# Scales of ScalarE's activations read from registers in place of SBUF columns

## The edit

Five of the ten scales are loaded once into registers of ScalarE, right behind the waits for them. The exponentials, the scaling of their bias and the evictions of qk, rq, rem and gate take their scale from a register. Their bias, where they have one, stays a column of SBUF. The latent exponentials (line 948) have no scale and stay as they were.

```diff
@@ -862,6 +862,12 @@
             act.dma_start(qkv_bias[:], qkv_b.rearrange("(c p) -> p c", p=P),
                           allow_slow_non_contiguous=True).then_inc(qkvb_in, 16)
 
+            r_exp, r_q, r_rq, r_rem, r_gate = (
+                act.alloc_register(f"r_{name}") for name in ("exp", "q", "rq", "rem", "gate"))
+
+            def load_scale(reg, column):
+                act.reg_load(reg, column[0:1].bitcast(I32))
+
             def copy_a():
 
                 act.wait_ge(a_turned, 1)
@@ -887,10 +893,10 @@
 
                 n = STEPS * g + s + 1
                 after(act, max_done, n)
-                act.activation(ebias[:, s % 2], negm[:, s % 2], ACT.Copy, scale=s_exp).then_inc(ebias_done, 1)
+                act.activation(ebias[:, s % 2], negm[:, s % 2], ACT.Copy, scale=r_exp).then_inc(ebias_done, 1)
                 after(act, ebias_done, n)
                 for h in range(HQ):
-                    ins = act.activation(prob[:, slot(g, s), h, :], prob[:, slot(g, s), h, :], ACT.Exp, scale=s_exp,
+                    ins = act.activation(prob[:, slot(g, s), h, :], prob[:, slot(g, s), h, :], ACT.Exp, scale=r_exp,
                                          bias=ebias[:, s % 2, h:h + 1], accum_out=psums[:, s % 2, h:h + 1])
                 ins.then_inc(exp_done, 1)
 
@@ -919,7 +925,7 @@
                     for u in range(2):
                         f = 2 * n + u
                         ins = act.activation(qk_f[:, n % 2, u, :], ring_bank(g, "qk", n)[:, u * GTOK:u * GTOK + GTOK],
-                                             ACT.Identity, bias=qk_bias[:, f:f + 1], scale=s_q)
+                                             ACT.Identity, bias=qk_bias[:, f:f + 1], scale=r_q)
                     ins.then_inc(qk_out, 1)
 
             def rq(g):
@@ -928,7 +934,7 @@
                     after(act, rq_mm, g + 2)
                     after(act, ls_mm, g + 1)
                     act.activation(rqT[:], ring_bank(g, "rq")[:, 0:GTOK], ACT.Identity, bias=rq_bias[:],
-                                   scale=s_rq).then_inc(rq_out, 1)
+                                   scale=r_rq).then_inc(rq_out, 1)
 
             def carry(g):
                 p = g % 2
@@ -965,7 +971,7 @@
                     for u in range(2):
                         f = 2 * n + u
                         ins = act.activation(rem[:, f, :], ring_bank(g, "rem", n)[:, u * GTOK:u * GTOK + GTOK],
-                                             ACT.Identity, bias=rout_bias[:, f:f + 1], scale=s_rem)
+                                             ACT.Identity, bias=rout_bias[:, f:f + 1], scale=r_rem)
                     ins.then_inc(rem_out, 1)
 
             def local(gg, pp, j):
@@ -982,7 +988,7 @@
                     n = GT_TILES * (g - 1) + j + 1
                     after(act, gate_mm, n)
                     after(act, gate_lo, n - GT_TILES)
-                    act.activation(gate[:, t], ring_bank(g, "gate", j)[:, 0:P], ACT.Tanh, scale=s_gate).then_inc(gate_out, 1)
+                    act.activation(gate[:, t], ring_bank(g, "gate", j)[:, 0:P], ACT.Tanh, scale=r_gate).then_inc(gate_out, 1)
                     after(act, gate_out, n)
                     act.activation(gate_h[:, t], gate[:, t], ACT.Copy, scale=gate_low_up[:]).then_inc(gate_hi, 1)
 
@@ -1022,6 +1028,7 @@
                         act.wait_ge(high_done["qk"], n + 1)
                         scale_in_place(act, "qk", n)
                     act.wait_ge(scales_done, 1)
+                    load_scale(r_exp, s_exp), load_scale(r_q, s_q)
                     qk(g, 0), qk(g, 1), qk(g, 2), qk(g, 3)
                     act.wait_ge(up_done, 2)
                     high_half(act, "rkv"), high_half(act, "rq"), high_half(act, "v")
@@ -1033,6 +1040,7 @@
                         act.activation(wout[:, 0, n * HALF:n * HALF + HALF], w_out[n], ACT.Abs,
                                        accum_out=out_sum[:, n:n + 1]).then_inc(out_sums, 1)
                     act.wait_ge(scales_done, 2)
+                    load_scale(r_rq, s_rq), load_scale(r_rem, s_rem), load_scale(r_gate, s_gate)
                     rq(g)
                     high_half(act, "rout")
                     act.wait_ge(high_done["rout"], 1)
```

## What the kernel has to compute

```python
# per sequence: x is 2048 x 512
x = x + attn(layernorm(x))
x = x + ffn(layernorm(x))

# attn: 16 heads of 32, local window of 128 keys
qkv = x @ qkv_w + qkv_b
scores = where(allowed, (q @ k.T) / sqrt(32), NEG)
local = softmax(scores) @ v
# latent part: 64 pooled tokens, 4 heads of 32
remote = (softmax(masked((x @ rq_w + rq_b) @ rk.T / sqrt(32))) @ rv) @ rout_w + rout_b
gate = sigmoid(local @ gl_w + remote_h @ gr_w)
mixed = gate * local + (1 - gate) * remote_h
out = mixed @ out_w + out_b
# ffn: x @ int4(kernel) + bias + (x @ a) @ b
```

## The kernel as it stood

| | |
|---|---|
| median of 3 runs | 454.37 us (452.94 to 454.77) |
| profiled execution: time and span of the slowest core (5) | 454.4 us |
| spans of the 8 cores | 444.8 to 454.4 us |
| PE busy | 401.3 us (88%), 4234 matmuls |
| DVE busy | 388.6 us (86%) |
| ACT busy | 320.3 us (70%), 992 instructions |
| POOL busy | 291.7 us (64%) |
| chain that ended last | PE 71%, ACT 12%, DVE 9%, issue 4%, DMA 3% |

### Its profile

The page is one execution under the profiler, slowest core; times in us unless marked ns, Lnnn a source line. Parts: engine busy times, 40 slices in busy tenths (PEclk is TensorE's granted clock), DMA queues, the critical chain, the costliest instruction groups (busy, mean ns, idle before and its releaser), DMA issues.

```text
span 454.4 us, 11726 instructions; the slowest of 8 cores (444.8 to 454.4 us)
## 1 busy us (share of the span) xinstructions
PE 401.3 (88%) x4234; PEld 275.5 (61%) x4234; DVE 388.6 (86%) x834; ACT 320.3 (70%) x992; POOL 291.7 (64%) x282
## 2 busy tenths in 40 slices
PE   0384989688988999999999999999999999899785
PEld 0273578357855886578647865786578655645432
DVE  4788959989999999899989998999998869979652
ACT  1454749988996698569856986589748965997411
POOL 3983204654877777577756785668756755846872
PEclk9997688969999999999999999999999999989799
DMA  6978401353025321872246123622343232000201
GB/s 175 289 75 269 111 2 28 78 71 107 13 60 126 108 50 46 150 130 43 53 122 154 40 60 84 175 48 71 83 128 48 71 94 71 2 2 1 92 25 69
DMA packets 45897, 38.95 MB, mean 86 GB/s; under 512 B 29888, under 2 KB 30912, under 8 KB 45840
## 3 DMA queue, kind: packets, MB, share of 16 engines
q1 hardware_dynamic: 43872, 38.03, 34.3%
q0 software_dynamic: 416, 0.17, 0.3%
q10 hardware_dynamic: 1552, 0.01, 0.2%
HBM read 15.64 MB, written 4.19 MB: 44 GB/s over the span
## 4 chain that ended last, share of the span: by engine, by line
PE 71%; ACT 12%; DVE 9%; issue 4%; DMA 3%; POOL 0%; SPq 0%; DVEq 0%; ACTq 0%
PE wide L542 45%; PE ps_loc L588 6%; PE ps_pt L573 6%; ACT prob L893 4%; PE ps_prev L556 3%; DMA stage<-L_attn_qkv_w 3%; PE ps_own L564 2%; PE wide L744 2%; PE wide L668 1%; DVE prob_t L1473 1%; ACT lat_s L948 1%; ACT prob L884 1%; DVE prob L1456 1%; PE wide L691 1%; ACT qk_f L921 1%
## 5 line engine op out<-in xcount | busy, mean ns | idle before, releaser
L893 ACT ACTIVATE prob<-prob,ebias,scales 128x128 f32<-128x128 f32 x256 | 123.3, 483 | 2.1
L1217 POOL TENSOR_TENSOR prob<-prob,pinv 128x512 f32<-128x512 f32 x64 | 66.7, 1042 | 81.6 <-DVE pinv L1465 81.6
L542 PE MATMUL wide<-xT,wqk 128*128 128x256 f16 x768 | 94.7, 283 | 4.3 <-DVE wqk L397 4.1
L542 PEld LDWEIGHTS wide<-xT,wqk 128*128 128x128 f16 x768 | 77.3, 102 | 16.0 <-DVE wqk L397 4.1
L884 ACT ACTIVATE prob<-ps_prev 128x512 f32<-128x512 f32 x60 | 35.3, 588 | 47.7 <-PE ps_prev L559 47.7
L1149 POOL TENSOR_TENSOR qk_s<-qk_f,qk_s 128x512 f16<-128x512 f32 x32 | 38.2, 1194 | 31.8 <-DVE qk_s L1547 31.7
L1456 DVE COPY_PREDICATED prob<-own_mask,ps_own 128x512 f32<-128x512 int32 x64 | 46.8, 731 | 6.5 <-ACT prob L884 4.6
L1472 DVE TENSOR_TENSOR prob_t<-ps_pt,prev_t 128x512 f32<-128x512 f32 x64 | 43.0, 671 | 7.7 <-PE ps_pt L573 7.7
L893 ACT ACTIVATION_READ_ACCUMULATOR prob<-prob,ebias,scales 128x1 f32 x256 | 47.9, 187 | 0.0
L542 PE MATMUL wide<-wffn,yT 128*128 128x512 f16 x192 | 47.6, 402 | 0.0
L1460 DVE TENSOR_REDUCE negm<-prob 128x4 f32<-128x512 f32 x64 | 43.9, 686 | 2.2
(11 more groups left out here) (238 smaller groups left out, 849.4 us busy)
## 6 DMA issues: line engine op xcount, KB each, us to landing
q_st<-qk_s SPq DMA_DIRECT2D x96, 64.0 KB, 2.0
k_st<-qk_s SPq DMA_DIRECT2D x96, 64.0 KB, 2.0
xin<-L_attn_x SPq DMA_DIRECT2D x8, 512.0 KB, 4.7
stage<-L_attn_x SPq DMA_DIRECT2D x8, 512.0 KB, 4.7
y<-stage SPq DMA_DIRECT2D x16, 256.0 KB, 2.1
stage<-L_attn_qkv_w SPq DMA_DIRECT2D x4, 512.0 KB, 10.3
vals<-L_attn_qkv_w SPq DMA_DIRECT2D x1, 1024.0 KB, 17.3
prob_t<-L_attn_rkv_w SPq DMA_DIRECT2D x1, 512.0 KB, 13.2
```

The source lines that it names most:

```text
L542: mm = pe.matmul(outp, lhs(a, k), rhs(b, k), start=(t == 0), stop=(t == len(terms) - 1))
L893: ins = act.activation(prob[:, slot(g, s), h, :], prob[:, slot(g, s), h, :], ACT.Exp, scale=s_exp, bias=ebias[:, s % 2, h:h + 1], accum_ou ...
L1217: pool.tensor_tensor(prob[:, slot(g, s)], prob[:, slot(g, s)], pinv[:, s % 2].unsqueeze(2).to_broadcast([P, HQ, P]), ALU.mult).then_inc(no ...
```

## Measured

Faster: a run takes 0.68% less time than it did.

The changed kernel took 450.78 us (median of 5, 449.48 to 452.28) beside 454.37 us for the kernel before on the same chip: ratio 0.9932, 95% interval 0.9910 to 0.9954. Run once more beside others it took 450.87 us against 453.66, ratio 0.9925 (0.9905 to 0.9945). The profiled execution took 449.2 us, and its cores 444.3 to 449.2 us.

What follows compares the result with a forecast made beforehand. TensorE was taken to bound the middle, ScalarE about 75 to 130 us and the last group. Of 4.4 us on the chain 3.3 were kept, with 0.1 charged for register loads: 451.2 us, range 448.0 to 454.8.

Steps and rivals of the forecast that it cites:

- 4.4 us won on the chain of waits: ScalarE's work on the chain: 2.7 us from line 893, 0.7 from nine bias scalings, about 1.0 from evictions and gates.
- The price of a column: Each scale that leaves SBUF was taken to save 80 ns in its ScalarE activation.
- 34 were foreseen: ScalarE's busy time of 320 us was to fall by some 34 us over 64 steps and the other evictions.
- Reading a register was taken as free: ScalarE's activations were charged nothing for reading a scale from a register, which no profile row shows.
- The route to a slower kernel: Register reads delay each ScalarE activation, say 120 ns against 80: 2 us lost, 456.5 us; slower by over 0.5%: 0.11.
- TensorE sets the pace in the middle: From 320 to 360 us TensorE is busy 40.00 of 40; a shorter ScalarE is worth next to nothing there.
- 3.4 us for the exponentials and their bias scaling: On the chain of waits: 2.7 us from the exponentials of line 893 and 0.7 from nine bias scalings.
- 1.0 for the evictions: On the chain of waits, the evictions of qk and rem and the gates were to give about 1.0 us.
- A quarter goes to VectorE: VectorE, 37.33 busy of 40 in the early stretch, takes over there; three quarters of 4.4 us stay, 3.3 us.

## Afterwards

### Why the prediction was right, and where a term was off

The prediction said 451.2 us, from 4.4 us won on the chain of waits less a quarter that VectorE would take; 450.78 us was measured, 3.6 us less than before. Below, the lead is how much earlier than before VectorE starts a given step's merge of scores, counted from ScalarE's first weight split, as the mean of the 8 cores of one profile. It is 2.9 us at the end.

- **The price of a column.** It was put at 80 ns from neighbouring rows, and measures 92 ns at the exponentials (483 to 391), 86 at the evictions of qk (551 to 465), 89 at the bias scaling (293 to 204) and 83 at the gate's tanh (351 to 268). ScalarE lost 37 us of busy time where 34 were foreseen. The Trainium skill, "ScalarE: Activation LUTs", section "What ACT_TABLE_LOAD costs", gives about 93 ns for each operand that is a pointer to a column. The trace agrees, with 83 to 92 ns.
- **Reading a register was taken as free.** It is: 268 ns with a register as scale, 270 and 265 ns for the same shape with no scale, in the kernels after and before. The route to a slower kernel, 120 ns for each activation's register, is ruled out by that (its sum was also a little high: 9 steps of five instructions at 40 ns more make 1.8 us and 456.2 us, not 456.5). The five loads take 0.28 to 0.47 us each, at 23.9 and at 49.0 us in the profiled core, behind ScalarE's waits for the scales.
- **TensorE sets the pace in the middle, so the gain is worth next to nothing there.** Right: with the registers in the 40 steps of groups 2 to 6 alone the kernel took 454.12 us against 454.63 (ratio 0.9986), with them in the other 24 steps alone 451.71 (ratio 0.9939). From group 2 to group 7 a core took 233.0 to 233.2 us with columns and with registers alike, but for one core of before with 234.6.
- **Which instructions carry it: 3.4 us for the exponentials and their bias scaling, 1.0 for the evictions.** The second term was too small. Registers in the exponentials alone gave 2.4 us, in the evictions alone 1.9 us; by the mean over all cores and runs, 1.2 and 1.3 us. It was worked out from their share of one chain, which ran over the evictions of qk for 3.6 us. But the sooner an eviction of qk is done, the sooner VectorE takes up its tile, for which it waited 2.8 us in all before: with the evictions alone in registers, at a like clock, a core won 0.5 us between its first merge and step 7 of group 0, and five of the eight 0.5 us more at step 5 of group 1. What they win ahead of the first merge is not settled: the lead there was 0.6 us, and two profiles with the same opening differ by as much.
- **A quarter goes to VectorE.** The size came out, the reason only in part. That VectorE holds the lead down fits the trace, though no run tests it: it has 38.80 us busy of 40 between 80 and 120 us, and from step 0 to step 4 of group 1 the lead stands still at 2.48 us. From 371 to 398 us core 5 won next to nothing; before, ScalarE's exponentials had a third of the chain there, with the change they have none of it, but what took over most was TensorE's projections (line 542, 40%) and not VectorE. And the largest loss was not foreseen: the lead is 3.4 us at step 5 of group 1 and 1.7 us at group 2, because TensorE's granted clock fell to its lower level in all 8 cores after a stretch with waits. With two of TensorE's products there computed twice, so that they filled the waits, the clock stayed at 1.00, and the lead was 3.13 us instead of 1.61. The clock had also given: of the 3.4 us, 0.6 went with fewer cores whose clock fell right behind the first merge (five of eight before, one after), and the 0.9 us ahead of that merge move with such falls too. That these gains and losses of the clock nearly cancel was luck, and the sum met the forecast by it.

The main cause of the outcome is shown: each activation with a uniform scale is 83 to 92 ns shorter, and that tells only where ScalarE ends last or hands on what TensorE and VectorE wait for. At a like clock this is 1.0 us between the first merge and step 7 of group 0, 0.9 us at step 5 of group 1 and 0.8 us in the last group, 2.7 of the 2.9 us of lead. The rest is the balance of the clock and of one late core of before: some 1.8 us won (0.9 ahead of the first merge, a part of which may be the shorter evictions', 0.6 behind it, 0.2 in the middle, 0.1 in the last group) against 1.7 us lost by group 2.

What stays open is what sets the clock's fall off. The waits in that stretch are as long before as after (0.72 and 1.32 us against 0.73 and 1.32); before, TensorE has one more, 0.8 us for GpSimd, some 4 us ahead of them. One core of eight fell to the lower clock there in the kernel with registers only in groups 2 to 6, whose instructions up to that point are those of before but for the five register loads. It took 17.79 us from step 5 of group 1 to group 2, where the seven others took 16.3. So the same work may meet a fall or not. That it depends on where in time the waits lie would fit, and is not shown.

### What to carry to other kernels

A scale that is equal in all partitions belongs in a register: it costs a load of 0.3 to 0.5 us once and frees about 90 ns in each activation, so the many short ones gain most (a fifth of a 128x128 exponential, three tenths of a 128x4 scaling). What that is worth is read from the stretches in which the engine ends last, not from its busy time: here 37 us of ScalarE gave 3.6. A gain of a few us is as large as what the falls of the clock shift between cores and profiles, so stretches are compared at a like clock. And where TensorE has waits, a lead may be taken back by its clock some microseconds on; compare the granted clock stretch by stretch and in all cores before a cause is named.

### What was not expected of the hardware

Where the clock falls changes when the steps shift. Between 129 and 136 us a fall began in 0 of 8 cores before, in 8 with the change (and in 8 when it was run again), in 8 with registers only in the first groups and the last, in 7 with the exponentials' registers alone, in 1 with the evictions' alone, in 1 with registers only in the middle groups, and in none with the waits filled. In this last kernel it fell near 391 to 394 us instead, in 6 cores; with the evictions' registers alone it did near 390 us in 2, before near 399 us in 1. The falls between 129 and 136 us cost a core 1.5 to 1.7 us each, those near 390 to 400 us 1.4 to 1.7. The Trainium skill, "TensorE: Matmul & The Clock Gate", section "What's actually happening", says that the gate sets the rate by how busy the engine has been recently. The filled waits agree: the clock stayed up when TensorE was busy for 5.00 and 4.63 of 5 us there, and fell behind 2.96 of 5. But the busy share of such a stretch does not decide alone: before, the same core was busy for 2.96 of 5 us too, from 127.5 to 132.5 us, and its clock stayed at 1.00.
